# Moving the first quarter of a selective scan from the weight preparation into the delta projection

## The diff under test

The scan code moves ahead of the delta loop. The eight channel blocks of scan quarter 0 are emitted inside the delta loop, in groups 1 to 3 before every third iteration, without any preparation step between them. The multiply delta times x is done for each group of 512 tokens right after the group's delta, as 8 short multiplies, instead of 8 long ones after Wo. The preparation of Wo keeps its work and waits by tokens where it had full barriers. The step generator is first called after all this, in the loop that also emits quarter 1; the number of its steps is unchanged.

```diff
-        def prep_square(d_wsrc, name):
+        def prep_square(d_wsrc, name, barrier=True, dma_waits=(), first_tr_waits=()):
             with nc.sbuf_tensor(f"{name}_nat", [128, KC, D], BF16) as wnat, \
                  nc.psum_tensor(f"{name}_pt", [128, KC, 1024], BF16) as pt:
                 t_w = sch.dma("gpsimd", f"{name}_nat",
                               lambda h: h.dma_start(out=wnat[:],
-                                                    in_=d_wsrc.rearrange("(ec p) d -> p ec d", p=128)))
+                                                    in_=d_wsrc.rearrange("(ec p) d -> p ec d", p=128)),
+                              waits=list(dma_waits))
...
+                            w += list(first_tr_waits)
...
-                sch.barrier()
+                if barrier:
+                    sch.barrier()
...
+        scan_done = {}
+        pend_saves = []
+        def flush_save(force=False):
+            while pend_saves and (force or len(pend_saves) > 1):
+                c_s, p_s, tok = pend_saves.pop(0)
+                sch.add("gpsimd",
+                        lambda h, c_=c_s, p=p_s: h.tensor_tensor(
+                            s_state[:, c_:c_ + 1], s_sig[:, p, QT - 1:QT], s_onesp[:],
+                            ALU.mult),
+                        waits=[tok, sch.chain("gpsimd")])
+            return ST("gpsimd")
+        def emit_B_dc(q, dc, inject=None, w_extra=()):
+            t0 = q * QT
+            for n in range(NSTATE):
+                pa = n % 4
+                ps = n % 2
+                col = dc * NSTATE + n
+                if n >= 4:
+                    key = (dc, n - 4)
+                else:
+                    key = ((dc - 1) % KC, NSTATE - 4 + n)
+                w_buf = [scan_done[key]] if key in scan_done else []
+                t_pool = flush_save()
+                sch.add("scalar",
+                        lambda h, d=dc, n_=n, p=pa: h.activation(
+                            out=s_abar[:, p, :], in_=delta_view[:, d, t0:t0 + QT],
+                            func=AF.Exp, scale=s_nega[:, d, n_:n_ + 1]),
+                        waits=w_buf + (list(w_extra) if n == 0 else []) + [sch.chain("scalar")])
+                t_exp = ST("scalar")
+                if q > 0:
+                    scan_done[(dc, n)] = sch.add("vector",
+                            lambda h, d=dc, c_=col, p=pa, s=ps: h.tensor_tensor_scan(
+                                s_sig[:, s, :], s_abar[:, p, :],
+                                lnT_view[:, d, t0:t0 + QT], s_state[:, c_:c_ + 1],
+                                ALU.mult, ALU.add),
+                            waits=[t_exp, t_pool, sch.chain("vector")])
+                else:
+                    scan_done[(dc, n)] = sch.add("vector",
+                            lambda h, d=dc, p=pa, s=ps: h.tensor_tensor_scan(
+                                s_sig[:, s, :], s_abar[:, p, :],
+                                lnT_view[:, d, t0:t0 + QT], 0.0,
+                                ALU.mult, ALU.add),
+                            waits=[t_exp, t_pool, sch.chain("vector")])
+                if q < 3:
+                    pend_saves.append((col, ps, scan_done[(dc, n)]))
+                if n == 0:
+                    sch.add("vector", lambda h, d=dc, n_=n, s=ps: h.tensor_scalar(
+                        s_ytmp[:], s_sig[:, s, :], s_bprm[:, d, n_:n_ + 1], None, ALU.mult),
+                        waits=[sch.chain("vector")])
+                elif n == NSTATE - 1:
+                    sch.add("vector", lambda h, d=dc, n_=n, s=ps: h.scalar_tensor_tensor(
+                        delta_view[:, d, t0:t0 + QT], s_sig[:, s, :],
+                        s_bprm[:, d, n_:n_ + 1], s_ytmp[:], ALU.mult, ALU.add),
+                        waits=[sch.chain("vector")])
+                else:
+                    sch.add("vector", lambda h, d=dc, n_=n, s=ps: h.scalar_tensor_tensor(
+                        s_ytmp[:], s_sig[:, s, :], s_bprm[:, d, n_:n_ + 1], s_ytmp[:],
+                        ALU.mult, ALU.add),
+                        waits=[sch.chain("vector")])
+                if inject is not None:
+                    inject()
...
+                bq0 = iter(range(KC))
+                t_ux0 = None
                 for g in range(4):
                     for ec in range(KC):
+                        if g >= 1 and ec % 3 == 0:
+                            dcb = next(bq0, None)
+                            if dcb is not None:
+                                emit_B_dc(0, dcb, w_extra=[t_ux0])
                         it = g * KC + ec
...
-            sch.barrier()
+                    t_mmw = ST("tensor")
+                    for d in range(KC):
+                        sch.add("vector", lambda h, d_=d, g_=g: h.tensor_tensor(
+                            lnT_view[:, d_, g_ * QT:(g_ + 1) * QT],
+                            lnT_view[:, d_, g_ * QT:(g_ + 1) * QT],
+                            delta_view[:, d_, g_ * QT:(g_ + 1) * QT], ALU.mult),
+                            waits=([t_mmw] if d == 0 else []) + [sch.chain("vector")])
+                    if g == 0:
+                        t_ux0 = ST("vector")
+                for dcb in bq0:
+                    emit_B_dc(0, dcb, w_extra=[t_ux0])
 
         if stop_phase <= 2:
             return _finish()
-        prep_square(d_wo, "wo")
-        sch.barrier()
-        for d in range(KC):
-            sch.add("vector", lambda h, d_=d: h.tensor_tensor(
-                lnT_view[:, d_, :], lnT_view[:, d_, :], delta_view[:, d_, :], ALU.mult),
-                waits=[sch.chain("vector")])
-        t_uxall = ST("vector")
+        sch.pe_fence()
+        prep_square(d_wo, "wo", barrier=False,
+                    dma_waits=[ST("scalar"), ST("vector")],
+                    first_tr_waits=[ST("scalar")])
+        t_wo = ST("scalar")
 
...
-        for dc in range(KC):
-            emit_B_dc(0, dc, inject=lambda: prep_step())
         flush_save(force=True)
         t_y0 = ST("vector")
         bq1 = iter(range(KC))
...
-        t_c_done = emit_C_q(0, w_first=[t_y0, t_prep_done], inject=c0_inject)
+        t_c_done = emit_C_q(0, w_first=[t_y0, t_prep_done, t_wo], inject=c0_inject)
```

More of the change, by code:

```diff
@@ L533, in build_nc @@
         prep_step2 = make_prep_driver([(d_wdn, d_tdT, D, DI, 4, "wdn")])
[L536 to L598, removed]
```

## The program it belongs to

```python
def attn(x, Wd, bd, a_log, b_param, Wo, bo):          # x: 2048 x 1024 per core
    delta = softplus(einsum('btd,ed->bte', x, Wd) + bd)
    a_pos = softplus(a_log) + 0.0001                  # 1024 x 16
    def step(state, (x_t, delta_t)):
        dt = delta_t[:, :, None]
        a_bar = exp(-dt * a_pos[None])
        state = a_bar * state + dt * b_param[None] * x_t[:, :, None]
        return state, state.sum(-1)
    y = scan(step, 0, (x, delta))
    return einsum('btd,ed->bte', y, Wo) + bo

def ffn(x, w_gate, w_up, w_down):                     # ternary weights, 4096 inner
    return bitlinear(silu(bitlinear(x, w_gate)) * bitlinear(x, w_up), w_down)

x = x + layernorm(attn(layernorm(x), ...))
x = x + layernorm(ffn(layernorm(x), ...))
```

## The kernel as it stood

| what | value |
|---|---|
| device time, median of 3 runs | 4298.11 us (4296.16 to 4301.5) |
| profiled execution, its own time | 4291.05 us |
| span of the profiled execution, slowest core | 4289.5 us |
| PE busy | 1330.2 us (31%) |
| DVE (vector engine) busy | 1493.7 us (35%) |
| ACT (scalar engine) busy | 1450.9 us (34%) |
| POOL (GpSimd) busy | 262.4 us (6%) |

### Profiler output for the unedited kernel

One profiled execution on the slowest core, in us unless ns is written; L12 is line 12 of the kernel. 1 busy time (PEld: TensorE's weight loads), 2 busy tenths in 40 slices (PEclk: granted clock), 3 DMA queues, 4 the chain that ended last, 5 costly groups with the idle time before them and its releaser, 6 DMA issues.

```text
span 4289.5 us, 25580 instructions; the slowest of 8 cores (4270.0 to 4289.5 us)
## 1 busy us (share of the span) xinstructions
PE 1330.2 (31%) x5260; PEld 536.1 (12%) x5260; DVE 1493.7 (35%) x1992; ACT 1450.9 (34%) x2106; POOL 262.4 (6%) x443
## 2 busy tenths in 40 slices
PE   1154001100000112011263541462532565517463
PEld 0111000000000000000121210121210222203221
DVE  0010257899500001000046784247883132021400
ACT  3533345533333443345322333322333211132201
POOL 0000012233100000000010121000000000000000
PEclk9975555555555556555586665685656786658766
DMA  4001321100133231322321011130101120112111
GB/s 63 0 0 20 108 89 59 59 0 0 44 113 117 88 101 37 117 88 79 116 90 40 31 39 39 39 95 14 44 25 39 59 88 30 39 39 89 59 40 49
DMA packets 164346, 245.36 MB, mean 57 GB/s; under 512 B 6113, under 2 KB 121058, under 8 KB 160098
## 3 DMA queue, kind: packets, MB, share of 16 engines
q1 hardware_dynamic: 159906, 235.07, 16.9%
q0 software_dynamic: 4288, 8.65, 1.4%
HBM read 218.80 MB, written 33.55 MB: 59 GB/s over the span
## 4 chain that ended last, share of the span: by engine, by line
ACT 23%; PE 23%; DVE 21%; DMA 18%; issue 9%; POOL 4%; ACTq 1%; DVEq 1%; SPq 0%; POOLq 0%
DVE s_sig L569 11%; PE pG L806 5%; PE pU L814 5%; PE pD L934 5%; DMA wu_buf<-wu 4%; DMA wdn_buf<-wdn 4%; POOL s_state L543 4%; DMA wg_buf<-wg 4%; PE pdA L328 3%; DMA s_td<-tdT 2%; DVE s_ytmp L593 2%; ACT s_h L896 2%; PE ptD L889 2%; ACT s_abar L562 2%; PE pW L631 2%
## 5 line engine op out<-in xcount | busy, mean ns | idle before, releaser
L562 ACT ACTIVATE s_abar<-s_dyq,s_nega 128x512 f32<-128x512 bf16 x512 | 369.4, 721 | 560.9 <-DVE s_sig L569 511.7
L569 DVE TENSOR_TENSOR_SCAN s_sig<-s_abar,s_state,s_lnf 128x512 bf16<-128x512 f32 x384 | 492.8, 1283 | 56.4 <-ACT s_abar L562 16.9
L934 PE MATMUL pD<-s_td,s_h 128*128 128x512 bf16 x1024 | 396.2, 572 | 215.9 <-DMA s_td<-tdT 212.4
L806 PE MATMUL pG<-s_tg,s_dyq 128*128 128x512 bf16 x1024 | 401.8, 392 | 135.4 <-DVE s_h L833 116.1
L814 PE MATMUL pU<-s_tu,s_dyq 128*128 128x512 bf16 x1024 | 400.8, 391 | 0.0
L593 DVE SCALAR_TENSOR_TENSOR s_ytmp<-s_sig,s_bprm,s_ytmp 128x512 bf16<-128x512 bf16 x448 | 336.4, 751 | 47.9 <-DVE s_sig L569 1.4
L833 DVE TENSOR_TENSOR s_h<-s_gtmp,pU 128x512 bf16<-128x512 bf16 x128 | 88.0, 687 | 713.5 <-ACT s_gtmp L826 713.5
L543 POOL TENSOR_TENSOR s_state<-s_sig,s_onesp 128x1 bf16<-128x1 bf16 x384 | 249.0, 648 | 1094.6 <-DVE s_sig L569 521.5
L826 ACT ACTIVATE s_gtmp<-pG,s_r1g 128x512 bf16<-128x512 f32 x128 | 88.0, 687 | 422.8 <-PE pU L814 253.6
L576 DVE TENSOR_TENSOR_SCAN s_sig<-s_abar,s_lnf 128x512 bf16<-128x512 f32 x128 | 156.8, 1225 | 143.6 <-ACT s_abar L562 133.2
L934 PEld LDWEIGHTS pD<-s_td,s_h 128*128 128x128 bf16 x1024 | 135.0, 136 | 476.3 <-issue 464.8
(11 more groups left out here) (156 smaller groups left out, 1791.5 us busy)
## 6 DMA issues: line engine op xcount, KB each, us to landing
wg_buf<-wg SPq DMA_DIRECT2D x32, 1024.0 KB, 4.9
wu_buf<-wu SPq DMA_DIRECT2D x32, 1024.0 KB, 5.3
wdn_buf<-wdn SPq DMA_DIRECT2D x32, 1024.0 KB, 5.0
s_tg<-tgT SPq DMA_DIRECT2D x64, 512.0 KB, 3.7
s_tu<-tuT SPq DMA_DIRECT2D x64, 512.0 KB, 4.8
s_td<-tdT SPq DMA_DIRECT2D x64, 512.0 KB, 3.6
tgT<-wg_stage SPq DMA_DIRECT2D x16, 512.0 KB, 3.2
tuT<-wu_stage SPq DMA_DIRECT2D x16, 512.0 KB, 3.5
```

Of the source, the lines that this page charges most:

```text
L562: lambda h, d=dc, n_=n, p=pa: h.activation(out=s_abar[:, p, :], in_=delta_view[:, d, t0:t0 + QT], func=AF.Exp, scale=s_nega[:, d, n_:n_ + 1]),
L569: lambda h, d=dc, c_=col, p=pa, s=ps: h.tensor_tensor_scan(s_sig[:, s, :], s_abar[:, p, :], lnT_view[:, d, t0:t0 + QT], s_state[:, c_:c_ + 1],
L806: h.matmul(pGs[c_][:], q1T_view[:, k, t_ * 128:(t_ + 1) * 128], s_tg[:, wp, k4_, :], start=(k == 0), stop=(k == KC - 1)),
L934: lambda h, c_=c, k=kc, p=par, s_=sub, f=hf: h.matmul(pDs[c_][:, f * 512:(f + 1) * 512], q2T_view[:, c_, k, :], s_td[:, p, s_, f * 512:(f ...
```

## Measured

New time over old: 1.0244, so slower.

The changed kernel takes 4403.0 us (median; 4400.5 to 4407.4) against 4298.2 us before: a ratio of 1.0244, 95% interval 1.0233 to 1.0255, or 105 us more. The prediction was 4397 us, slower.

What follows compares the result with a forecast made beforehand. Two serial loops were taken as bounds: delta-loop engines taking turns, and scans filling the vector engine. Blocks +218 us, short multiplies +12 and preparation -129 gave +101 us, hence 4397 us, range 4360 to 4425.

Steps and rivals of the forecast that it cites:

- The main cause: Weight preparation and delta loop: the preparation loses the scans beside it, the loop hides almost nothing; sum +101 us.
- The cost of a block in the delta loop: Delta loop: next matmuls wait for a block's last exponential, about 27.3 us; eight blocks add 218 us.
- That the loop hides little: Delta loop: only a block's last four scans, about 9 us, cover an iteration, as exponentials run four scans ahead.
- The short multiplies: Delta times x in the delta loop: 32 nearly serial short multiplies add about 12 us, estimated from eight long ones' 10.53 us.
- The preparation stretch: Long multiplies to start of wu: 786 us becomes 657, quarter 1 with gaps 322 plus rest of wg 334; saves 129.
- The sum: Whole kernel: 218 us for blocks plus 12 for multiplies minus 129 saved in preparation gives +101 us.
- That later stages stay as they are: Stages after the preparation of wg, from wu on: claimed to stay unchanged.
- The strongest rival: Delta iterations hide wholly under scans, block costs 14 us, quarter 1 gapless: about 4262 us; faster by over 0.2% given 0.04.

## Review

### Why the prediction was right

**The main cause.** The prediction said that the preparation of the weights loses the scans that ran beside it, while the delta loop offers almost nothing to hide them under. This is what happened. The change takes the scans of quarter 0 away from the weight preparation, where 128 preparation steps ran beside them, and lays them into a loop that hides little of them. The delta loop grows from 203.7 to 442.9 us (+239), and the preparation of wg with the scans beside it shrinks only from 786.0 to 661.4 us (-125). Taking the scans away saves less than they cost elsewhere, because the steps that ran beside them have to run in any case. With the scans left in their old place and only the steps beside them taken away, the kernel took 4455 us, 159 us more than before (one run); the move into the delta loop wins back 52 us of that. With the change kept and the steps put under quarter 1 instead, it took 4254.6 us, 148 us less than the changed kernel and 1.0% less than the kernel before, with the delta loop as long as ever (444 us). So the scans in the delta loop are not a loss by themselves; the loss is that quarter 1 took over eight steps only, so that wg's remaining steps ran for 338 us with an idle vector engine.

**The cost of a block in the delta loop** (a block is the 16 states of one channel block; an iteration is eight matmuls, a softplus and an addition; predicted 27.3 us above the iteration): 27.8 us, since the matmuls behind a block wait 30.75 us where they wait 2.95 us without one. The distance of the first two blocks, 47.1 us, less three iterations of 6.52 us gives 27.5 us. The prediction named the matmuls' wait for the block's last exponential, and in the changed kernel that is the wait that ends last. But it is not the only limit, and the mechanism was given in part: with that wait taken away the distance only fell to 46.4 us, and the time did not move measurably (4405.8 against 4403.0 us). The second limit is the vector engine's queue: the addition that ends an iteration stands behind the block's last scan, and the next softplus waits for it. The two limits lie within 0.7 us of each other, so the size came out right with either.

**That the loop hides little.** This holds for the chosen order, not for the loop: of each three iterations one ran under the scans and two with the vector engine nearly idle. With the same 128 states spread, five or six before each iteration, the delta loop took 389 us (54 us less than in blocks) and the kernel 4348 us (55 us less). The vector engine's own work there is 285 us of the 443.

**The short multiplies** (predicted 12 us): four times 4.13 us, 16.5 us. The estimate took the 10.53 us of the eight long ones nearly as they were, 1.32 us for 2048 elements each; a short one, on 512 elements, takes 0.52 us, more than a quarter of that. The delta loop went over the forecast by 9 us, 239 us against 218 + 12 = 230 us. The matmuls' waits behind the eight blocks add up to 257.0 us, 233 us more than eight waits of 2.95 us, and the last group's multiplies, which come behind all blocks, add 4: this is 237.5 us of the 239.2. Of it the blocks are 222 us (8 x 27.8), 4 us over the forecast, and the multiplies 15 us, 3 us over.

**The preparation stretch** (predicted 657 us): 661.4 us. Quarter 1 took 323 us against 322: 9.1 us to the first scan, then one block every 39 to 40.6 us where a block's vector work spans 35.5 us, since each block's exponentials, and the saves left from the block before, queue behind a preparation step whose load was issued late. The remaining steps took 338 us against 334.

**The sum.** +239.2 + 1.0 - 124.6 is +116 us in the traces; with the other stretches the spans differ by 110.5 us, and the medians by 105 us. The forecast's sum was +101 us. The terms that it priced thus came out 15 us above it; that 4397 us lies within 6 us of the measured 4403 us is in part luck, since the other stretches were 5 us shorter and the medians differ by 5 us less than the two traces. That later stages stay as they are held: wu took 396 us in both, and the rest differed by 7 us of 2669.

The strongest rival, that iterations would hide under the scans altogether and quarter 1 have no gaps, did not come about in this order of the work; the spread states go part of the way (the loop is 185 us longer than before the change, instead of 239) and still leave the kernel 1.3% slower than before.

### What to carry to other kernels

Before moving work off a stretch, ask what ran beside it: moving a stage that fills the vector engine away from work that leaves it idle saves only the part that was not overlapped, and the work left behind must get a new partner (here the same steps under the next quarter were worth 148 us). Where engines run their queues in order, it pays to lay independent work in small portions that fit the other engines' turn, not in blocks several turns long (here 55 us). When two waits end within a microsecond, taking away the one that the profile names first yields almost nothing; look for what the next instruction of every engine stands behind.

### What the runs showed of the hardware

The state saves on GpSimd, an operation on one element per partition, take 0.70 us beside a multiply-add of 0.75 us, 0.30 us beside a multiplication of 0.35 us, and 0.19 us at the start of the scans of the kernel before, where the vector engine was idle. Timeline, one line of the kernel before, then the kernel after:

```profile
467.24 0.19 POOL L543 TENSOR_TENSOR s_state<-s_sig,s_onesp 128x1 bf16<-128x1 bf16 x1
...
259.97 0.35 DVE L304 TENSOR_SCALAR s_ytmp<-s_sig,s_bprm 128x512 bf16<-128x512 bf16 x1
260.08 0.30 POOL L263 TENSOR_TENSOR s_state<-s_sig,s_onesp 128x1 bf16<-128x1 bf16 x1 [222.84 <-DVE s_sig L296]
260.43 1.22 DVE L296 TENSOR_TENSOR_SCAN s_sig<-s_abar,s_lnf 128x512 bf16<-128x512 f32 x1
261.75 0.75 DVE L313 SCALAR_TENSOR_TENSOR s_ytmp<-s_sig,s_bprm,s_ytmp 128x512 bf16<-128x512 bf16 x1
261.86 0.70 POOL L263 TENSOR_TENSOR s_state<-s_sig,s_onesp 128x1 bf16<-128x1 bf16 x1 [1.48 <-DVE s_sig L296]
```

In these rows each save starts 0.1 us after the vector instruction and ends 0.06 us after it (262.56 against 262.50). The Trainium skill, "SBUF — State Buffer", section "Who interferes with whom", says that a vector instruction with two SBUF inputs contends with a GpSimd instruction that reads SBUF, that the ports which the two share are an exclusive lock, and that the order of issue decides who waits. The rows of the multiply-add agree: the save that started second ends with it. The multiplication reads one tile and a column of scalars, and why a save waits for that too is not shown. The scans lose nothing by the saves: in quarter 1, with saves, and in the last quarter, which has none, a scan follows every 2.24 us (717.93 to 720.17, and 3309.77 to 3312.01).

A scan over 512 elements takes 1.225 us where the multiply-add over as many takes 0.751 us. The Trainium skill, "DVE: opcode table, instruction layouts, handler registers and perf-mode slots", section "6. Datapath and trigger behaviour", states that the built-in scan runs at half throughput, and the longer time points the same way, though no run here shows the cause. With a start value read from memory it takes 1.283 us.
